# A graph network on one core: fetching some quads' rows one by one against gathering all of them on GpSimd

**Profile.** The page is one execution under the profiler, slowest core; times in us unless marked ns, Lnnn a source line. Parts: engine busy times, 40 slices in busy tenths (PEclk is TensorE's granted clock), DMA queues, the critical chain, the costliest instruction groups (busy, mean ns, idle before and its releaser), DMA issues. The chain is left out here.

```text
span 20464.9 us, 176272 instructions
## 1 busy us (share of the span) xinstructions
PE 7887.3 (39%) x37282; PEld 6279.5 (31%) x37282; DVE 6583.0 (32%) x14435; ACT 1536.0 (8%) x3978; POOL 11444.9 (56%) x12037
## 2 busy tenths in 40 slices
PE   2222222222233333365655543343443334334444
PEld 1222222222221111255555532232332223223323
DVE  4444443444443333233333331121221112322112
ACT  3000000000001000122222210000000000100000
POOL 4666655666646666654544545565465556356555
PEclk5555555555655555688888865555555555555555
DMA  5222213111111111222222321111111111111111
GB/s 136 52 52 52 52 46 57 44 44 44 44 38 20 25 27 23 43 70 69 70 68 69 70 62 37 37 46 38 56 47 37 38 37 47 37 38 47 41 39 49
DMA packets 1319746, 996.38 MB, mean 49 GB/s; under 512 B 759983, under 2 KB 1141132, under 8 KB 1316902
## 3 DMA queue, kind: packets, MB, share of 16 engines
q0 software_dynamic: 384896, 686.86, 13.0%
q1 hardware_dynamic: 703358, 276.09, 5.8%
q10 hardware_dynamic: 230728, 25.44, 0.9%
HBM read 868.48 MB, written 132.38 MB: 49 GB/s over the span
## 5 line engine op out<-in xcount | busy, mean ns | idle before, releaser
L851 POOL DMA_INDIRECT wk<-tab,srcT x4912 | 4638.0, 944 | 3767.2 <-issue 1421.9
L970 POOL DMA_INDIRECT hs<-tab_g,srcT x3328 | 3150.4, 947 | 1884.2 <-issue 948.3
L885 PE MATMUL PS<-wk 128*128 128x128 f32 x9888 | 2520.7, 434 | 3593.1 <-DMA wk<-tab,srcT 3329.1
L885 PEld LDWEIGHTS PS<-wk 128*128 128x128 f32 x9888 | 2159.7, 322 | 4216.3 <-DMA wk<-tab,srcT 3895.9
L919 DVE TENSOR_TENSOR F<-F,PS 128x512 f32 x1248 | 856.2, 686 | 6647.8 <-remote 3684.5
L1910 POOL DMA_INDIRECT wk<-tab,hs x1776 | 1679.0, 945 | 1706.4 <-DMA hs<-rec_d 1140.6
L1830 POOL DMA_INDIRECT rec_d<-hs x1664 | 1619.4, 973 | 832.0 <-issue 523.0
L1161 DVE TENSOR_TENSOR F<-F,PS 128x126 f32 x3328 | 950.5, 286 | 2570.4 <-ACT hs L1060 1127.5
L1117 PE MATMUL PS<-wk,hs 128*128 128x128 f32 x6656 | 1272.9, 369 | 741.5 <-DVE hs L1146 576.4
L1117 PEld LDWEIGHTS PS<-wk,hs 128*128 128x128 f32 x6656 | 1183.2, 275 | 833.2 <-issue 774.3
L1097 PE MATMUL PS<-ident,wk 128*128 128x128 f32 (+1 forms) x104 | 45.1, 434 | 2253.6 <-ACT wk L1041 2145.0
(11 more groups left out here) (400 smaller groups left out, 11220.6 us busy)
## 6 DMA issues: line engine op xcount, KB each, us to landing
hs<-tab_b SPq DMA_DIRECT2D x1776, 56.0 KB
own_rows<-tab SPq DMA_DIRECT2D x6144, 0.5 KB
wk<-tab,srcT POOLq DMA_INDIRECT x4912
wk<-tab ACTq DMA_DIRECT2D x4096, 0.5 KB
hs<-tab_g,srcT POOLq DMA_INDIRECT x3328
wk<-tab,hs POOLq DMA_INDIRECT x1776
rec_d<-hs POOLq DMA_INDIRECT x1664
rec_d<-F SPq DMA_DIRECT2D x1, 15984.0 KB
```

The lines of the kernel that those rows point to most:

```text
L851: pool.indirect_dma_start(gbuf[m % 4 * QUAD + u], None, table, bass.IndirectOffsetOnAxis(srcT[:, edges_of(k)], 0))\
L885: last = pe.matmul(to, rows[u], onehot[j], start=False, stop=u == QUAD - 1, skip_group_check=True)
L970: pool.indirect_dma_start(gt[n % 2][:, j, :], None, table, bass.IndirectOffsetOnAxis(srcT[:, n * BT + j:n * BT + j + 1], 0)).then_inc(half ...
```

**Starting point.**

| | us |
|---|---|
| median of 3 runs | 20450.03 (20449.54 to 20452.80) |
| span of the profiled execution | 20464.9 |
| first to last gather of pass 0 | 11955.5 to 14732.3 |
| first to last gather of pass 1 | 14815.7 to 17591.5 |
| first to last gather of pass 2 | 17744.5 to 20424.2 |

**Computes.**

```
# L2, twice:  conv(h, W, b)
agg = segment_sum(h[src] * norm[:, None], dst, num_segments=n)
# L3:
msg_sum = segment_sum(hn[src], dst, num_segments=n)
h_neigh = msg_sum / maximum(deg, 1.0)[:, None]
```

**Change tried.**

`fetch_rows`, its buffers `own_rows`, `own_nums`, `rows_a` and `nums_a` and its semaphores are taken out. GpSimd gathers all 416 quads of each pass, so that the quad number `g` takes the place of its own count `m`: quad `g` goes to buffer `g % 4`, and at even `g` it waits for `summed` of quad `g - 3`. TensorE waits for the gathers alone. Nothing else is changed.

```diff
-RPER, RNUM = 100, 4
-ROW_SP, ROW_ACT = 94, 99
...
-        own_rows = sb("own_rows", [P, RQ * P])
-        own_nums = sb("own_nums", [1, RQ * P], I32)
...
-        nums_in = sig("nums_in")
-        nums_a_in = sig("nums_a_in")
-        row_in = [[sig(f"row_in{a}_{u}", 0) for u in range(RQ)] for a in range(3)]
-        row_a_in = [[sig(f"row_a_in{a}_{u}", 0) for u in range(RQ)] for a in range(2)]
...
-        def fetch_rows(eng, kind, table, first, buf, nums, nums_sig, row_sigs):
...
-        rows_a, nums_a = wk[:, 36 * P:40 * P], st6[0:1, 0:QUAD * P].bitcast(I32)
-
-        def aggregate(number, table, loading=(), pe_beside=None, dve_beside=None, act_program=None, last_load=None):
+        def aggregate(table, loading=(), pe_beside=None, dve_beside=None, act_program=None, last_load=None):
...
-            by_sp = [ROW_SP + RPER * i for i in range(RNUM)]
-            by_act = [ROW_ACT + RPER * i for i in range(RNUM)] if number < 2 else []
-            by_tile = [g for g in range(NQD) if g not in by_sp and g not in by_act]
...
-                    fetch_rows(sp, mybir.EngineType.SP, table, ROW_SP, own_rows[:, :], own_nums[:, :], nums_in, row_in[number])
...
-                    for m, g in enumerate(by_tile):
-                        if m % 2 == 0 and m >= 4:
-                            pool.wait_ge(summed.sem, summed.after(by_tile[m - 3] + 1))
+                    for g in range(NQD):
+                        if g % 2 == 0 and g >= 4:
+                            pool.wait_ge(summed.sem, summed.after(g - 2))
                         for u in range(QUAD):
                             k = g * QUAD + u
-                            pool.indirect_dma_start(gbuf[m % 4 * QUAD + u], None, table, bass.IndirectOffsetOnAxis(srcT[:, edges_of(k)], 0))\
-                                .then_inc(gathered[m % 4].sem, 16)
+                            pool.indirect_dma_start(gbuf[g % 4 * QUAD + u], None, table, bass.IndirectOffsetOnAxis(srcT[:, edges_of(k)], 0))\
+                                .then_inc(gathered[g % 4].sem, 16)
...
-                        if g in by_sp:
-                            for s in row_in[number]:
-                                pe.wait_ge(s.sem, s.after((by_sp.index(g) + 1) * 16 * P))
-                            rows = [tile_of(own_rows, u) for u in range(QUAD)]
-                        elif g in by_act:
-                            for s in row_a_in[number]:
-                                pe.wait_ge(s.sem, s.after((by_act.index(g) + 1) * 16 * P))
-                            rows = [tile_of(rows_a, u) for u in range(QUAD)]
-                        else:
-                            m = by_tile.index(g)
-                            pe.wait_ge(gathered[m % 4].sem, gathered[m % 4].after((m // 4 + 1) * 16 * QUAD))
-                            rows = gbuf[m % 4 * QUAD:(m % 4 + 1) * QUAD]
+                        pe.wait_ge(gathered[g % 4].sem, gathered[g % 4].after((g // 4 + 1) * 16 * QUAD))
+                        rows = gbuf[g % 4 * QUAD:(g % 4 + 1) * QUAD]
...
-                if number < 2:
-                    @block.scalar
-                    def _(act):
-                        fetch_rows(act, mybir.EngineType.Activation, table, ROW_ACT, rows_a, nums_a, nums_a_in, row_a_in[number])
```

More of the change, by code:

```diff
@@ L924, in aggregate @@
             for a, s in enumerate(gathered[0:4]):
[L925 to L928, removed]
+                s.passed(16 * QUAD * (NQD // 4))
             summed.passed(NQD)
@@ L2234, in build @@
         columns = lambda n: [(bcol[:, m:m + 1], colv(t["L2_gnn_" + name + n])) for m, name in enumerate(("b", "g", "be"))]
-        aggregate(0, tab, loading=columns("1") + [(W[0], t["L2_gnn_W1"]), (W[1], t["L2_gnn_W2"])],
+        aggregate(tab, loading=columns("1") + [(W[0], t["L2_gnn_W1"]), (W[1], t["L2_gnn_W2"])],
                   pe_beside=turn_own_rows, dve_beside=add_own_rows, last_load=bring_dinv)
@@ L2249, in add_bias @@
                 v.tensor_tensor(xg, xg, every(bias_ps), ALU.add)
-        aggregate(1, tab, loading=columns("2") + [(W[0], t["L2_gnn_Wf"]), (bias_b[0], row(t["L2_gnn_bf"]).broadcast_to([P, D]))],
+        aggregate(tab, loading=columns("2") + [(W[0], t["L2_gnn_Wf"]), (bias_b[0], row(t["L2_gnn_bf"]).broadcast_to([P, D]))],
                   dve_beside=add_bias)
@@ L2402, in own_rows_dve @@
                 v.tensor_tensor(xc, xc, extra_ps[:, 0:len(tiles_in(c)) * P], ALU.add).then_inc(dve_a.sem, 1)
-        aggregate(2, tab, loading=[(W[0], t["L3_gnn_W_self"]), (W[1], t["L3_gnn_W_neigh"]),
+        aggregate(tab, loading=[(W[0], t["L3_gnn_W_self"]), (W[1], t["L3_gnn_W_neigh"]),
                                 (bias_b[0], row(t["L3_gnn_b"]).broadcast_to([P, D])),
```

**After the run.** The edit saved 5.6% of the run time.

The changed kernel takes 19308.85 us (median of 4 runs, 19299.85 to 19319.77) against 20451.42 us before: the ratio is 0.9441, with a 95% interval from 0.9428 to 0.9454. It is 5.6% faster. The forecast was 19287 us with a range from 19200 to 19400.

A forecast was written before the change was run, and what follows sets the result against it. The prediction took the arrival of rows as the bound: GpSimd's gathers plus twelve waits for SP's fetches. Replacing passes of 8232.3 us by 4989 x 1.417 = 7069 saves 1163: 20450 - 1163 = 19287 us, range 19200 to 19400.

The forecast's parts named there:

- The bound: Plain aggregation: GpSimd's gathers set the pace, and TensorE also waits 1361.2 us in 12 pieces for SP's `own_rows`.
- The 80 gathers added: GpSimd gathers the 20 formerly fetched quads of four, making each pass 1664 gathers.
- The pace after: Passes without row fetches: 1.417 us a gather (34.00 us for 24); the body's 1.436 kept for the range's top.
- the tails of before: Old kernel's stretches behind each pass's last SP quad, both fetchers through: pauses of about 4.3 us, 34.00 us apart.
- The sum: Three passes: 4989 intervals x 1.417 = 7069 us against 8232.3 before, a saving of 1163 us.
- The moved broadcast: First pass: SP's `dinv_d` broadcast moves to about quad 300, costed at nothing; 28 us if it held the gathers.
- The fetch's arithmetic: SP's fetch: 512 rows take some 662 us, 1.29 us each; TensorE needs them after 532, lacking about 130 us.
- the same lack: Later SP fetches: 99 quads, about 567 us, to hide in, so about 130 us is lacking at each of twelve.
- Shared DMA in the other direction: Rival, gathers: fetches slow them through shared DMA; without fetches pace falls to 1.25 us, 18454 us; chance 8%.
- More frequent pauses: Rival, GpSimd's gathers: 4.3 us pauses at each second boundary, 1.50 us a gather, 19701 us; chance 5%.
- a pause at each boundary: Rival: GpSimd waits for TensorE at every eight gathers, 1.75 us a gather, 20949 us, slower by 499; chance 2%.
- waits from another cause: Rival, aggregation: something else is late at the same places, so only 113 us of gathers are added, 20563 us; 1%.

**Why the prediction was right, step by step.**

**The bound.** Right. The twelve waits were the fetches' own; with either queue's fetches left in, waits stay (12 of 97 us for SP alone, 8 of 66 us for ACT alone), and with both out, none is left.

**The 80 gathers added.** Right: 4992 in the group, 0.943 us each on the mean, and three passes of one length.

**The pace after.** Right, and this was the choice that mattered: 34.00 us for 24 gathers, 1.417 us, all through the passes. Taking the tails of before as the model, rather than its body, is worth 95 us between 1.417 and 1.436. The reason given, that the shorter cycle hangs on the fetches, held in the main: the body is slower than the tail by 0.019 us a gather, and fetches alone added 0.012 (SP) and 0.016 us (both queues), each read from one trace.

**The sum.** The passes were forecast at 7069 us and measured at 7067.9. The 22 us by which the median is above the forecast lie outside them: 12.6 us in stages and joints that the change doesn't touch, the rest in the difference between the span and the median, which was carried over as 15 us. In the result the profiled execution's span and the median are 4 us apart.

**The moved broadcast.** Right at nothing: the first pass, where it now runs beside gathers, lasts 2355.8 us, the second 2354.8.

**The fetch's arithmetic.** The explanation of the waits by "1.29 us each" gave the right first wait but is not a price. The prediction had the two paces of a row before it, 1.38 and 0.50 us, and divided by the mixture; its 1.38 us was read from 29 us, and 400 us give 1.8. Nor does its account of the later waits add up: 662 us less the 567 of 99 quads leave 95, not "the same lack", and the second wait is 124.83 us:

```profile
13300.17 2.04 PE L885 MATMUL PS<-wk,own_rows 128*128 128x128 f32 x8 [124.83 <-DMA own_rows<-tab]
```

Left out were the four quads that lie gathered when a wait ends and the quad that ACT fetches, which shorten the time to hide in by about 29 us. The sum didn't hang on it, since it replaced whole passes. The run with quads 138 apart did: 19320 us would have been a ratio of 0.945, and it was 0.9605.

**The rivals.** Shared DMA in the other direction (18454 us): the gathers' own 0.944 us didn't change when 10240 row DMAs went. The Trainium skill's "DMA: Bandwidth & Descriptors", "Issuing engines are not separate DMA queues", says that DMAs of all engines interleave on the same 16 DMA engines. The traces fit that for the rows, which gathers slow threefold, but don't show that the shared engines are the reason: these were busy 16 to 18% of the time, and SP's register instructions were stretched too. For the gathers they show hardly anything of it. And the fetches were worth less than the saved issue time that the prediction took from this rule: where they were fully hidden, they gained nothing (19493.96 against 19488.54 us). More frequent pauses, a pause at each boundary, and waits from another cause did not appear.

**What stays open.**

What GpSimd's pauses are. The timeline of the changed kernel, DVE and TensorE, around the pause that ends at 13013.85:

```profile
12996.02 2.08 PE L843 MATMUL PS<-wk 128*128 128x128 f32 x8 [2.39 <-DMA wk<-tab,srcT]
...
13001.09 2.08 PE L843 MATMUL PS<-wk 128*128 128x128 f32 x8 [2.46 <-DMA wk<-tab,srcT]
...
13006.01 2.07 PE L843 MATMUL PS<-wk 128*128 128x128 f32 x8 [2.31 <-DMA wk<-tab,srcT]
...
13011.34 2.07 PE L843 MATMUL PS<-wk 128*128 128x128 f32 x8 [2.73 <-DMA wk<-tab,srcT]
```

```profile
13008.05 0.69 DVE L872 TENSOR_TENSOR F<-F,PS 128x512 f32 x1 [12.94 <-remote]
13013.71 0.69 DVE L872 TENSOR_TENSOR F<-F,PS 128x512 f32 x1 [4.97 <-PE PS L843]
...
13015.81 0.69 DVE L872 TENSOR_TENSOR F<-F,PS 128x512 f32 x1 [0.28 <-issue]
13016.70 0.69 DVE L872 TENSOR_TENSOR F<-F,PS 128x512 f32 x1 [0.20 <-issue]
```

These are four quads in order. The first is through TensorE at 12998.1 by the trace, and DVE, which is idle, adds it at 13008.05; the second, done at 13003.2, at 13013.71, and GpSimd, which waits for the same semaphore, goes on at 13013.85. The last two follow at once. So `summed` reaches both engines up to 10 us after the recorded matmuls, and the last of a bundle when GpSimd has stopped. Whether the recorded starts of matmuls are early, or the report is late, can't be told from these traces. That the gathers land late is unlikely: TensorE starts 2.5 us after the start of a quad's last gather, at the end of a cycle as at its start (13017.59 and 13020.12).

```profile
13042.56 0.94 POOL L819 DMA_INDIRECT wk<-tab,srcT  x1 [0.30 <-issue]
...
13045.02 2.08 PE L843 MATMUL PS<-wk 128*128 128x128 f32 x8 [2.33 <-DMA wk<-tab,srcT]
```

GpSimd's waits in line 819 (822 with six buffers) for `summed`, that is, for TensorE or a releaser that the profile calls remote, over the whole span:

| run | waits | us |
|---|---|---|
| changed kernel, result | 210 | 901 |
| changed kernel, again | 216 | 962 |
| wait at each quad | 279 | 919 |
| six gather buffers | 234 | 918 |
| a quarter of the matmuls | 196 | 817 |
| register loads every fourth quad | 219 | 893 |
| no register loads | 282 | 911 |

The number and length of the waits change, their sum hardly does. That looks like a rate of about 1.42 us a gather that something behind the gathers' issue can't exceed, rather than like a pause with a cause of its own; this is argued, and no run tests it. The register loads are ruled out, the number of matmuls as the main cause; room is not, since the one-hot matrices never got more. What is at stake is (1.417 - 1.25) x 4989 = 833 us.

No run beat the changed kernel by more than could be measured.

**What to carry to other kernels.**

Where a second queue takes over part of a slow engine's work, it pays only if it is ready before it is needed, and here it gained nothing even then; price it with the main stream running beside it, since a pace that includes its own waits is too good (here 1.29 us a row instead of 1.7 to 1.8). A wait for a helper stops the main stream, and so hides how slow the helper, or a second helper, really is. When a buffer is deepened as a test, look for the other buffers of the same ring, here the one-hot matrices. And when a pass is to be forecast without some part, look for a stretch of the old trace in which that part is already over: here 80 us at the end of each pass gave its pace to three digits. (In another set the same changed kernel ran at 1.429 us, so ratios carry over better than times.)

**What the runs showed of the hardware that was not expected.**

A DMA of one 512-byte row issued by SP took 0.52 us with GpSimd stopped and 1.67 us beside GpSimd's indirect gathers of 128 rows, although the DMA engines were busy only 18% of that time; the gathers' own 0.944 us did not change. A register instruction of SP, otherwise 29 ns, took up to 1.4 us beside the gathers. And the semaphore of a finished group of matmuls, by the trace, reached two waiting engines up to 10 us late, in a cycle of 24 gathers. More room for gathers and less work for TensorE changed the cycle, but hardly what GpSimd lost by it.
